# A recommendation tower with 27 embedding tables: one table moved from GpSimd's gathers to TensorE's one-hot selection

### What does this kernel compute?

```python
e = jnp.stack([tbl_0[ids[:, 0]], tbl_1[ids[:, 1]], ..., tbl_26[ids[:, 26]]], axis=1)   # 2048 x 27 x 128
dot = jnp.einsum('bnd,bmd->bnm', e, e)
z = dot.reshape(2048, 27 * 27)[:, [i * 27 + j for j in range(1, 27) for i in range(j)]]
h = jnp.concatenate([z, dense_ctx], axis=1)           # 2048 x 367
h = jnp.maximum(h @ W_top1 + b_top1, 0.0)             # 512
h = jnp.maximum(h @ W_top2 + b_top2, 0.0)             # 256
y = h @ W_top3                                        # 1
```

### Which lines change?

Table 1, of 1250 rows, leaves `GATHERED` and becomes the ninth picked table, of ten chunks. There are 18 gathers per tile, 288 in all; the last bankful of transposes of a tile has two instead of three. Each slab has a ninth pick of ten chunks, 20 matmuls, and one more spread of ids. In the loops this pick stands behind the last dot products of the first slab's list, and between layer results 5 and 6 in the lists of slabs 1 and 2. In the start, one more table is loaded and split. The ring has five one-hots instead of seven, and `ys` shares a tile with the picked ids.

```diff
-PICKED_ROWS = {5: 1000, 11: 1000, 15: 1000, 17: 1000, 18: 1000, 24: 1000, 25: 1000, 26: 1000}
+PICKED_ROWS = {5: 1000, 11: 1000, 15: 1000, 17: 1000, 18: 1000, 24: 1000, 25: 1000, 26: 1000, 1: 1250}
...
-RING = 7
+RING = 5
 RAW = 2
+YS = 32
...
-               + turn(3, *BANKS) + pick_of(5, 6) + dots_of(3, 0) + pick_of(7) + dots_of(3, 1))
+               + turn(3, *BANKS) + pick_of(5, 6) + dots_of(3, 0) + pick_of(7) + dots_of(3, 1) + pick_of(8))
...
          + turn(3, 0, 1) + layer_of(4) + turn(3, 2, 3, 4) + pick_of(6) + dots_of(3, 0) + pick_of(7) + dots_of(3, 1)
-         + layer_of(5, 6))
+         + layer_of(5) + pick_of(8) + layer_of(6))
...
-        pids = sb("pids", [NP, SAMPLES], F16)
+        pids_and_y = sb("pids_and_y", [YS + 1, SAMPLES], F16)
+        pids = pids_and_y[0:NP, :]
+        ys = pids_and_y[YS:YS + 1, 0:2 * SLAB].bitcast(F32)
...
-        ys = sb("ys", [1, SLAB])
```

### Where does the old version spend its time?

One profiled execution on the slowest core, in us unless ns is written; L12 is line 12 of the kernel. 1 busy time (PEld: TensorE's weight loads), 2 busy tenths in 40 slices (PEclk: granted clock), 3 DMA queues, 4 the chain that ended last, 5 costly groups with the idle time before them and its releaser, 6 DMA issues.

```text
span 430.2 us, 12214 instructions
## 1 busy us (share of the span) xinstructions
PE 340.5 (79%) x5208; PEld 235.8 (55%) x5208; DVE 182.8 (43%) x290; ACT 153.0 (36%) x230; POOL 300.3 (70%) x308
## 2 busy tenths in 40 slices
PE   1968964979889954998998899989995178889546
PEld 0645743757657541665673566756644135457446
DVE  3864943546955940364450862744511101212100
ACT  2342435262432611644442435444432113234212
POOL 5887877777777777777777777777777777776000
PEclk9995998697969995999999899999998579999787
DMA  4442642222222564222223642222236522445030
GB/s 119 151 141 72 166 122 57 52 57 54 56 57 52 142 177 120 58 52 58 55 55 105 193 146 57 52 58 52 57 84 190 153 55 57 113 128 108 15 69 0
DMA packets 43449, 38.35 MB, mean 89 GB/s; under 512 B 21349, under 2 KB 36052, under 8 KB 43392
## 3 DMA queue, kind: packets, MB, share of 16 engines
q0 software_dynamic: 9728, 19.94, 18.2%
q1 hardware_dynamic: 33366, 17.46, 14.8%
q10 hardware_dynamic: 306, 0.20, 0.2%
HBM read 28.72 MB, written 8.86 MB: 87 GB/s over the span
## 4 chain that ended last, share of the span: by engine, by line
PE 47%; DMA 14%; ACT 10%; POOL 10%; issue 9%; SPq 7%; DVE 1%; POOLq 0%; ACTq 0%
PE pick L564 12%; PE pick L565 10%; PE dots L587 10%; POOL rows L254 10%; PE layer L614 8%; DMA grams<-z 6%; SPq L308 4%; ACT eT L377 4%; PE turned L539 3%; DMA zT<-grams 2%; ACT eT L370 2%; DMA rows<-in_tbl,index 2%; DMA b2s<-in_b 2%; PE idb L548 2%; ACT z L408 2%
## 5 line engine op out<-in xcount | busy, mean ns | idle before, releaser
L254 POOL DMA_INDIRECT rows<-in_tbl,index x304 | 300.1, 987 | 95.5 <-issue 91.7
L488 DVE TENSOR_SCALAR onehot<-idb,row_of 125x512 fp32r<-125x512 f32 x192 | 130.0, 744 | 122.7 <-PE pick L565 98.8
L564 PE MATMUL pick<-onehot,hi 125*128 125x512 f32 x224 | 98.8, 441 | 1.4 <-DVE onehot L488 1.0
L565 PE MATMUL pick<-onehot,lo 125*128 125x512 f32 x224 | 94.4, 421 | 0.0
L587 PE MATMUL dots<-eT 128*27 128x27 f32 x4096 | 59.3, 196 | 20.0 <-issue 13.3
L587 PEld LDWEIGHTS dots<-eT 128*27 128x27 f32 x4096 | 48.2, 106 | 36.1 <-issue 31.2
L539 PE MATMUL turned<-ident,rows 128*128 128x128 f32 x304 | 45.4, 286 | 23.4 <-ACT eT L370 15.1
L564 PEld LDWEIGHTS pick<-onehot,hi 125*128 125x128 f32 x224 | 46.6, 208 | 20.3 <-issue 5.9
L614 PE MATMUL layer<-zT,w1s 125*128 125x512 f32 (+5 forms) x90 | 42.2, 613 | 18.1 <-DMA zT<-grams 16.6
L539 PEld LDWEIGHTS turned<-ident,rows 128*128 128x128 f32 x304 | 34.9, 144 | 39.3 <-issue 21.8
L565 PEld LDWEIGHTS pick<-onehot,lo 125*128 125x128 f32 x224 | 46.7, 208 | 9.4
(11 more groups left out here) (43 smaller groups left out, 155.0 us busy)
## 6 DMA issues: line engine op xcount, KB each, us to landing
grams<-z SPq DMA_DIRECT2D x12, 540.0 KB
rows<-in_tbl,index POOLq DMA_INDIRECT x304
z<-in_tbl SPq DMA_DIRECT2D x8, 500.0 KB
zT<-grams SPq DMA_DIRECT2D x9, 234.0 KB
last_grams<-z SPq DMA_DIRECT2D x4, 270.0 KB
last_grams<-z SPq DMA_DIRECT2D x8, 135.0 KB
w2s<-in_w SPq DMA_DIRECT2D x1, 512.0 KB
w1s<-in_w SPq DMA_DIRECT2D x2, 250.0 KB
```

Of the source, the lines that this page charges most:

```text
L254: pool.indirect_dma_start(rows[:, t % 2, a, :], None, tables[f], bass.IndirectOffsetOnAxis(ap=index[:, t, f:f + 1].bitcast(U32), axis=0),) ...
L488: nc.vector.tensor_scalar(onehot[:, i % RING, :], spread_out, row_of[:, i:i + 1], None, ALU.is_equal).then_inc(onehot_ready, 1)
L564: nc.tensor.matmul(bank[:, :], hi[:, part], onehot[:, i % RING, :], start=c == 0, stop=False)
L565: nc.tensor.matmul(bank[:, :], lo[:, part], onehot[:, i % RING, :], start=False, stop=c == CHUNKS[k] - 1).then_inc(onehot_used, 1)
```

### How fast was the old version?

| | |
|---|---|
| time, median of 3 runs | 433.2 us (429.45 to 438.78) |
| the profiled execution: its time, its span | 432.03 us, 430.2 us |
| PE busy (TensorE matmul) | 340.5 us, 79% |
| PEld busy (weight loads, beside PE) | 235.8 us, 55% |
| POOL busy (GpSimd) | 300.3 us, 70% |
| DVE busy (VectorE) | 182.8 us, 43% |
| ACT busy (ScalarE) | 153.0 us, 36% |
| spread of ids (L548), one matmul | x32, mean 475 ns |
| transpose of gathered rows (L539), one | x304, mean 286 ns |
| one-hot from PSUM (L488), one | x192, mean 744 ns |
| one-hot from SBUF (L488, first slab), one | x64, mean 489 ns |

### What did the forecast say?

Nearly level TensorE and GpSimd paths, GpSimd setting the end: TensorE frees the last buffer at 376 us, 23 us of gathers end at 399 instead of 396; 3 us slower plus 2 for coupling gave 438 us, range 429 to 449.

### What happened to the run time?

New time over old: 1.048, so slower.

| | before | after |
|---|---|---|
| time, median (range) | 431.87 us of 4 runs (429.45 to 438.78) | 452.41 us of 4 runs (450.84 to 456.96) |
| ratio to the kernel before | | 1.048, interval 1.042 to 1.055 |
| profiled execution: time, span | 432.03, 430.2 us | 452.52, 450.7 us |
| PE busy | 340.5 us | 361.8 us |
| POOL busy | 300.3 us | 288.0 us |

The account below looks back on a forecast made before the run.

Parts of the forecast that it names:

- GpSimd sets the end of the last slab: Last slab: the chain passes to GpSimd at 362 us, so its gathers, ending at 399 instead of 396 us, set the end.
- buffer free at 376 us: Last tile: TensorE frees its row buffer at about 362 + 14 = 376 us, after added picks and a longer start.
- 23 us of gathers: Last tile: once its buffer is free, GpSimd needs 18 x 1.29 = 23 us, so ends at 399 us.
- a tail of some 33 us: After the last gather lands: dot products, DRAM round trip and layers take some 33 us, unchanged by the change.
- a delay of 14 us: TensorE before the last tile: it frees that tile's buffer 14 us after 362 us; GpSimd's end moves only 3 us.
- The pick's price, 9.1 us: TensorE, each slab: ten pairs of 0.441 + 0.421 us and a spread of 0.475, so 9.1 us, less four transposes, 1.1.
- VectorE's 744 ns per one-hot with a pair of 862 ns: Ring of five: VectorE's 744 ns per one-hot is below TensorE's 862 ns per pair, so it still feeds the picks.
- Two of three picks hidden in TensorE's waits for zT: Loops: picks behind the first slab's dots and in slab 2 fall mostly into 16.6 us of waits; slab 1's costs 8.
- The start, 8 us: Start: the ninth table is loaded and split ahead of the weights, and picked, for about 8 us more.

### Why was the prediction wrong?

It gave 438 us, 429 to 449; the kernel took 452.4 us against 431.9.

**Main cause.** The time was set by TensorE's own order of work, from the start to the last slab, and the change lengthened that, while the GpSimd time that it gave back was worth nothing. With 14 gathers taken out of the kernel before and nothing added, it took 437.4 us against 433.1, no gain, where 18 us would have come off if GpSimd had set the time. In the changed kernel the last transposes stand 17.7 us behind the last gather. With the new table's pick left out of the loops the changed kernel took 440.2 us. So 12.2 us are the picks in the loops, and 7.1 over the kernel before in those rounds (433.1) stay, the longer start less the transposes saved. Where the 20.5 us between the two traces lie (us on TensorE; slabs are counted 0 to 3, tiles 0 to 15):

| stretch | before | after | difference |
|---|---|---|---|
| start, up to the first slab's list | 63.5 | 72.0 | +8.5 |
| slab 0 | 76.85 | 78.8 | +1.95 |
| up to the first layer (wait for zT; the new pick stands in it) | 26.95 | 24.5 | -2.45 |
| slab 1, with the new pick | 70.9 | 76.4 | +5.5 |
| slab 2, up to its last dots | 78.5 | 84.6 | +6.1 |
| up to the last slab's first layer (wait for zT, new pick in it) | 28.1 | 26.4 | -1.7 |
| tiles 12 and 13, up to tile 14's dots | 34.8 | 35.1 | +0.3 |
| tile 14's dots up to tile 15's | 19.5 | 23.4 | +3.9 |
| tile 15's dots and the end | 31.1 | 29.5 | -1.6 |

**The step that failed: GpSimd sets the end of the last slab.** The prediction took it from the chain, which passes to GpSimd at 362 us: buffer free at 376 us, 23 us of gathers, a tail of some 33 us behind their landing. The first two numbers came nearly true (tile 13 was transposed at 379.8 us, the last gather was issued by 403.6), but 47 us followed the end of its issue instead of 34. TensorE's own list needed 36.6 us from tile 13's transposes to tile 15's in the kernel before, and 41.2 us in the changed one, both more than the 23 us of gathers. In the kernel before, TensorE arrived there 0.44 us before the rows did; GpSimd and TensorE ended level. Of two level paths the chain shows one, and a delay of 14 us on the other is not cut to 3: it goes through whole. With 14 us added to 430 the same sum gives 444, inside the range but over 2% slower. The other 7 us lie mostly in slab 2 and tile 14 (+6.1 and +3.9 us in the table), for which the sum had no term.

**The pick's price, 9.1 us: too high by about four.** The prediction added the durations of both matmuls, 0.441 + 0.421 us per chunk. But matmuls overlap: each lasts 0.39 us and the next starts 0.227 us behind it (granted clock 1.00), and what counts is start to start. The pick of ten chunks in slab 1's list ran from its first to its last matmul like this:

```profile
241.58 0.80 PE L566 MATMUL pick<-onehot,hi 125*128 125x512 f32 x1
242.22 0.40 PE L567 MATMUL pick<-onehot,lo 125*128 125x512 f32 x1
...
246.44 0.40 PE L567 MATMUL pick<-onehot,lo 125*128 125x512 f32 x1
```

That is 5.2 us, up to the next layer's first matmul at 246.76. This slip made the sum larger and so partly hid the missing terms. The same slip compared VectorE's 744 ns per one-hot with a pair of 862 ns and found VectorE faster. It is slower than TensorE's pair of 0.455 us; this pick still ran at TensorE's pace, most likely because the ring is full when a pick begins and VectorE needs to make only five more (5 x 0.744 us) while TensorE takes nine pairs (9 x 0.455 us). Five slots are enough for that: the ring alone changed 433.1 to 433.3 us, with picks of eight chunks.

**Two of three picks hidden in TensorE's waits for zT (the dot products on their way back from DRAM): right.** TensorE waits 8.2 us for zT with the picks and 19.8 us without them.

**The start, 8 us: right in size.** The ninth table's load has to wait until one of the two buffers for tables not yet split is free, runs from 51.2 to 61.1 us, and its split, one-hots and pick come behind it; the first slab's list began at 72.0 instead of 63.5 us. With four such buffers it began at 66.0 us and the kernel took 449.1 us, in the direction expected, though the ranges overlap.

**What the sum lacked: breaks inside the dot products, and the low clock behind them.** In two places of the changed kernel a tile's 256 pairs of load and matmul are broken twice by idle time without a reason in the profile, and TensorE then works at 0.52 to 0.68 of its clock. From these dots to the transposes behind the next layer results, in us:

| TensorE's code | beginning of slab 2 | tile 14 |
|---|---|---|
| as in the kernel before (as it was, with a ring of five, with 14 gathers left out) | 7.9, 8.2, 7.8 | 11.7, 11.5, 11.1 |
| changed kernel without its loop picks | 7.3 | 11.4 |
| as in the changed kernel (as it was, with four buffers for unsplit tables) | 13.0, 12.0 | 16.4, 16.3 |

So the two places cost 4 to 5 us each. The gain at the end (-1.6 us in the table above) has the same source in good part: before, tile 15's dots have two breaks, 2.39 and 2.01 us, and take 7.3 us; now they have one, 2.45 us, and take 5.1. Moving all of TensorE's later instructions in the changed kernel by 72 pairs moved the breaks by 72 pairs and restored the clock in tile 14 (16.4 to 11.0 us), so they depend on where the change happened to put the code; in slab 2 the clock stayed low (0.57) and 11.3 us were needed. What the breaks cost in the median is not shown. The median with the code moved was the same (452.4 us, runs of 444.7 to 458.4), and in its trace other places lost what tile 14 gained. Over a whole execution the unexplained idle time in the dot products does not tell the codes apart either: 13.3, 18.2 and 19.2 us in the three traces of the first row, 21.3 and 18.9 in the two of the last.

The Trainium skill, page "TensorE: Matmul & The Clock Gate", section on the HAM clock gate, says that the chip gates TensorE's clock by how busy it has been, between 1.2 and 2.4 GHz; the trace agrees, with 0.52 granted from 273 to 278 us behind dots that had been broken for 1.54 and 2.18 us, and 1.00 at the same place in the kernel without its loop picks, where the one break was 0.47 us.

One part of the change was not tried alone: the results `ys` share a tile with the picked ids. No wait in the traces points to it. The wait for the ids at the start is 9.7 us with it and 9.6 without.

### What carries over to other kernels?

When an engine is busy back to back to the end, ask how long the other one would have needed without it: follow the second engine's own list through the last stage, and look at its last wait for the first. A wait of 0.44 us means that the two are level. Here relief of the one gained nothing (14 gathers fewer, 437.4 us against 433.1), and what was added to the other was paid, except for what fell into another of its waits (two of three picks). Price added matmuls by the distance between starts (0.227 us here), not by their durations (0.44 and 0.42 us).

### What did the hardware show that was not expected?

TensorE's instructions come in blocks. The dot products of a tile are 256 pairs of weight load and matmul. Breaks of mostly 0.8 to 2.5 us inside them stand 128 pairs apart, in the same place of the program in kernels that share the code before it (after 124 and 252 pairs of tile 14 in the changed kernel, and again when it has four buffers for unsplit tables). They move by half as many pairs as instructions are put in front: with 144 in front, 124 and 252 became 52 (not seen) and 180; with 112 in front of the kernel before, 184 (seen with the ring of five) became 128, with the next at 256. The page's instruction queue fits: 45 packets, 0.74 MB, 16.4 KB each, in an execution of 12447 recorded instructions, an estimate of 277 to a packet.

```profile
q8 instruction: 45, 0.74, 0.7%
```

A boundary cost nothing where slow instructions stood ahead of it (after 58 pairs of tile 15, behind the layers), and mostly 0.8 to 2.5 us where a hundred or more quick pairs did, though not in every execution: behind 184 pairs of tile 14 it was 1.20 us with the ring of five and nothing in the kernel before, with the same TensorE code. The Trainium skill, page "Runtime: NRT & Kernel Launch", section on instruction fetch, has blocks of 256 instructions, which agrees, and calls the cost of crossing a boundary mostly hidden; here it was not in the dot products (2.13 and 2.45 us), and the measurement decides.

A semaphore instruction is not free either: 144 of them on TensorE's queue put its first matmul off from 9.7 to 22.8 us, and 112 from 9.6 to 17.9. The 32 more cost 4.9 us, an estimate of 0.15 us each; the first ones ran while TensorE had to wait for the ids anyway.
